# An LSTM and a spectral layer on eight cores: loads reordered, G and M moved into step 2

### Which function is being tuned?

```python
x = x + layernorm(lstm(layernorm(x), w, u, bias))
x = x + layernorm(spectral(layernorm(x), real, imag) + ffn_bias)

def lstm(x, w, u, bias):        # over the 8 steps t of a core
    g = x[t] @ w + bias + h @ u # 512 x 2048 weights: gates I, F, O and C
    c = sigmoid(F) * c + sigmoid(I) * tanh(C)
    h = sigmoid(O) * tanh(c)

def spectral(x, real, imag):    # 512 x 512 complex spectrum
    return real_part(ifft(fft(x) @ (real + 1j * imag)))
```

### Which lines change?

- The queue carries x(0), x(1), w of gate C, w of I, x(2), w of O and F, all of u, x(3), and only then the spectrum, the bases and its edge row. Each half of a weight has a semaphore of its own.
- TensorE: three blank products open banks and six follow (before: one and five); only C's bias is spread ahead of x(0). Three blank products stand behind the turn of x(0). The C products of steps 0 and 1 alternate by chunk of w. The other three biases are spread among the x parts. x(2) is turned by TensorE instead of through DRAM, x2(0) through DRAM instead of by TensorE.
- G is made in step 2 between its h parts F and O, M after the x part (3, F). y(0), y(1), y(2) are made in steps 3, 4 and 5.
- The row fold works in place in the stage tiles; F's and M's raw values lie where their lo parts come. x(5) to x(7) have tiles of their own, loaded once M is done.

```diff
-    X_ORDER = [(0, C), (1, C), (0, I), (0, O), (1, I), (1, F), (1, O)]
+    X_ORDER = [(0, C), (1, C), (0, I), (1, I), (0, O), (1, O), (1, F)]
...
             load_x(0)
+            load_x(1)
             load(("w", C))
-            load_x(1)
             load(("w", I))
+            load_x(2)
             load(("w", O))
+            load(("w", F))
+            for g in U_GATES:
+                load(("u", g))
+            load_x(3)
             load_spectrum(0)
-            sp.dma_start(edge[0:1], spectrum_edge).then_inc(edge_loaded, 16)
-            load(("w", F))
+            write_blocks("h", 1)
+            read_blocks("h", 1)
             load_spectrum(1)
             sp.dma_start(t_hi_raw[:], basis_hi).then_inc(basis_hi_loaded, 16)
             sp.dma_start(t_lo_raw[:], basis_lo).then_inc(basis_lo_loaded, 16)
-            load(("u", C))
-            load_x(2)
-            load(("u", I))
-            load(("u", F))
-            load_x(3)
-            load(("u", O))
-            write_blocks("x", 2)
-            read_blocks("x", 2)
+            load_edge()
+            load_x(4)
+            write_blocks("x", 3)
+            read_blocks("x", 3)
...
+            def c_products(t, k, last=False):
+                bank = psum[:, bank_of(t, C), :]
+                hi, lo = left_hi[t], left_lo[t]
+                wait_split_hi(("w", C), k)
+                add_to(bank, hi[:, k, :], w_hi[C][:, k, :])
+                pe.wait_ge(x_lo_ready, t + 1)
+                add_to(bank, lo[:, k, :], w_hi[C][:, k, :])
+                wait_split(("w", C), k)
+                return add_to(bank, hi[:, k, :], w_lo[C][:, k, :], last=last and t == 0)
...
+                c_products(0, 0)
+                turn_x(1)
+                c_products(0, 1)
+                pe.wait_ge(seeded[C], 1)
+                pe.wait_ge(x_hi_ready, 2)
+                c_products(1, 0)
+                c_products(1, 1)
+                spread_bias(I)
+                c_products(0, 2)
+                c_products(1, 2)
+                c_products(0, 3, last=True).then_inc(x_done, 1)
+                c_products(1, 3, last=True).then_inc(x_done, 1)
...
-            for g in SPREAD_ORDER:
-                spread_bias(g)
+            spread_bias(C)
             pe.wait_ge(ident_ready, 1)
             turn_first_x()
-            first_x_part()
-            x_part(1, C)
+            fill(3)
+            first_c_parts()
+            spread_bias(F)
+            spread_bias(O)
             x_part(0, I)
+            x_part(1, I)
             x_part(0, O)
-            x_part(1, I)
-            x_part(1, F)
+            turn_x(2)
             x_part(1, O)
             turn_h0()
...
+            x_part(1, F)
             for t in range(1, T):
-                h_part(t, C)
-                h_part(t, I)
-                h_part(t, F)
-                if 2 < t <= T - LATE:
-                    feed_forward(t - 1)
+                for g in (C, I, F):
+                    h_part(t, g)
+                if t == 2:
+                    make_g()
                 h_part(t, O)
                 if t < T - 1:
                     x_part(t + 1, C)
-                    if t == 2:
-                        feed_forward(t - 1)
                     x_part(t + 1, I)
                     x_part(t + 1, F)
-                    if t == 1:
-                        turn_x2(0)
+                    if t == 2:
+                        make_m()
+                    if 0 <= t - 3 < EARLY_Y:
+                        feed_forward(t - 3)
                     x_part(t + 1, O)
-                    if t == 1:
-                        feed_forward(0)
...
             for t in range(1, T):
                 last = t == T - 1
                 if 1 < t < T - 1:
                     x_lo(t + 1)
+                if t == 2:
+                    fold_rows(1)
+                    fold_columns(2)
+                    fold_columns(3)
...
                 cell_ic(t)
+                if t == 2:
+                    f_lo_part(2)
+                    f_lo_part(3)
```

More of the change, by code:

```diff
@@ L63, in h_count, with last_x_part @@
         return 4 * (t - 1) + g + 1
+    def last_x_part(t):
+        return max(x_count(t, g) for g in gates_of(t))
     def bank_of(t, g):
-        return F if (t, g) == (0, C) else g
+        return {C: F, I: Y_BANK, O: X2_BANK}[g] if t == 0 else g
     def read_before(t, g):
-        if t == 0 or (t, g) == (1, C):
-            return None
-        return (C, 1) if (t, g) == (1, F) else (g, t - 1 if g == F else t)
+        if t < 2:
+            return (C, 1) if (t, g) == (1, F) else None
+        return g, t - 1 if g == F else t
     def seed_count(t, g):
@@ L99, in build @@
     LATE = 5
+    EARLY_Y = 3
+    H_BANK, X_BANK, X2_BANK, Y_BANK = 4, 5, 6, 7
     with ExitStack() as ctx:
@@ L152, in build @@
         with ExitStack() as loading:
-            stage = [sb(f"stage{r}", [P, KC, 512], F32, loading) for r in range(2)]
             bias_row = sb("bias_row", [4, H], F32, loading)
@@ L157, in build @@
             pick = sb("pick", [4, 4, P], F32R, loading)
+        with ExitStack() as folding_rows:
+            stage = [sb(f"stage{r}", [P, KC, 512], F32, folding_rows) for r in range(2)]
+            real_sum = sb("real_sum", [P, D], F32, folding_rows)
         with ExitStack() as making_g:
@@ L164, in build @@
         x2_lo = [sb(f"x2_lo{i}", [P, KC, P], F32R) for i in range(X2_RING)]
+        y_tile = sb("y_tile", [P, Y_RING, D])
         x_late = sb("x_late", [P, D])
-        y_tile = sb("y_tile", [P, Y_RING, D])
         ffn_bias_all = sb("ffn_bias_all", [P, D])
-        t_hi_raw, t_hi = raw_and_rounded("t_hi", [P, STARTS[-1]])
-        t_lo_raw, t_lo = raw_and_rounded("t_lo", [P, STARTS[-1]])
+        with ExitStack() as transforming:
+            t_hi_raw, t_hi = raw_and_rounded("t_hi", [P, STARTS[-1]], transforming)
+            t_lo_raw, t_lo = raw_and_rounded("t_lo", [P, STARTS[-1]], transforming)
+        x_after = sb("x_after", [P, T - X_FIRST - 1, D])
+        sb("fill_after", [P, 2 * (STARTS[-1] + 4) - (T - X_FIRST - 1) * D])
         with ExitStack() as folding:
             f_hi = sb("f_hi", [P, KC, D], F32R, folding)
-            f_lo = sb("f_lo", [P, KC, D], F32R, folding)
+            f_raw, f_lo = raw_and_rounded("f_lo", [P, KC, D], folding)
         m_hi = sb("m_hi", [P, KC, D], F32R)
-        m_lo = sb("m_lo", [P, KC, D], F32R)
+        m_raw, m_lo = raw_and_rounded("m_lo", [P, KC, D])
         w_hi, w_lo, w_raw = {}, {}, {}
@@ L200, in build @@
             u_raw[g], u_lo[g] = raw_and_rounded(f"u_lo{g}", [P, KC, H])
[L201 to L205, removed]
         u_hi[O] = sb("u_hi_o", [P, KC, H], F32R)
@@ L212, in build @@
         NB = P // BLOCK
-        turned_by_dma = {("x", t) for t in range(2, T)}
+        turned_by_dma = {("x", t) for t in range(3, T)}
         turned_by_dma |= {("h", t) for t in range(1, T - 1)}
-        turned_by_dma |= {("x2", t) for t in range(1, T - 1)}
+        turned_by_dma |= {("x2", t) for t in range(T - 1)}
         tile_of = {"x": xn, "h": h_tile, "x2": x2}
         def blocks_in(kind, t):
-            if (kind, t) == ("x", 2):
-                return gate_c
             return {"x": gate_f, "h": gate_io, "x2": xn2}[kind]
@@ L227, in turns_before @@
             return len([s for s in range(t) if (kind, s) in turned_by_dma])
-        x_ring = [x_tile[:, i] for i in range(X_RING - 1)] + [x_late[:]]
-        x_at = [x_ring[t % X_RING] for t in range(T)]
+        x_at = [x_tile[:, i] for i in range(X_FIRST)] + [x_late[:]] + [x_after[:, i] for i in range(T - X_FIRST - 1)]
         x2_hi_at = [x2_hi[t % X2_RING] for t in range(T - LATE_X2)] + x2_late_hi
@@ L241, in build @@
         first_loaded = [sem(f"first_loaded{k}") for k in range(KC)]
-        weight_loaded = {load: sem(f"loaded_{load[0]}{load[1]}") for load in WEIGHTS[1:]}
+        weight_loaded = {(load, n): sem(f"loaded_{load[0]}{load[1]}_{n}") for load in WEIGHTS[1:]
+                         for n in range(len(pieces(load)))}
         spectrum_loaded = [sem(f"spectrum_loaded{r}") for r in range(2)]
@@ L341, in y_banks @@
             return [(LATE_BANKS[max(0, t - (T - LATE))], slice(0, D))]
[L343 removed]
+        WARM_PRODUCTS = 6
         G_ORDER = (2, 0, 1, 3)
@@ L357, in wait_loaded @@
             else:
-                eng.wait_ge(weight_loaded[load], 16)
+                eng.wait_ge(weight_loaded[load, piece], 16)
         def flat(tile):
@@ L386, in read_blocks, with load_piece, load @@
                         sp.dma_start(place[p * BLOCK:(p + 1) * BLOCK], source[p]).then_inc(landed[kind], 16)
-            def load(load):
-                place = raw_of[load[0]][load[1]]
+            def load_piece(load, n):
+                ks, place = pieces(load)[n], raw_of[load[0]][load[1]]
                 source = (w if load[0] == "w" else u).rearrange("(k p) n -> p k n", p=P)
                 column = COLUMN_OF_GATE[load[1]] * H
[L393 to L399, removed]
```

(303 more changed lines are left out.)

107 lines of the change are left out of this document (30 added, 77 removed).

### Where does the old version spend its time?

The page is one execution under the profiler, slowest core; times in us unless marked ns, Lnnn a source line. Parts: engine busy times, 40 slices in busy tenths (PEclk is TensorE's granted clock), DMA queues, the critical chain, the costliest instruction groups (busy, mean ns, idle before and its releaser), DMA issues.

```text
span 225.5 us, 2760 instructions; the slowest of 8 cores (223.0 to 225.5 us)
## 1 busy us (share of the span) xinstructions
PE 211.0 (94%) x946; PEld 172.5 (76%) x946; DVE 142.5 (63%) x296; ACT 93.4 (41%) x152; POOL 34.8 (15%) x58
## 2 busy tenths in 40 slices
PE   5859999779999999999999999999999999999990
PEld 3537888768888888888888888888888888888880
DVE  3538785998898865790449625943593367126983
ACT  3639493846852228214632155016501651035051
POOL 4010000000022311313004200400040002001273
PEclk9755999999999999999999999999999999999998
DMA  5999999643201142146302360241025102300023
GB/s 110 215 313 335 326 316 336 179 176 81 89 0 47 46 132 57 47 141 158 124 0 85 114 169 9 90 154 35 0 79 168 36 3 93 96 0 0 0 93 140
DMA packets 20424, 25.89 MB, mean 115 GB/s; under 512 B 1973, under 2 KB 11445, under 8 KB 20154
## 3 DMA queue, kind: packets, MB, share of 16 engines
q1 hardware_dynamic: 20258, 25.58, 37.1%
q10 hardware_dynamic: 152, 0.14, 0.2%
HBM read 18.89 MB, written 6.82 MB: 114 GB/s over the span
## 4 chain that ended last, share of the span: by engine, by line
PE 83%; DMA 4%; DVE 4%; POOL 3%; ACT 1%; SPq 1%; issue 1%; POOLq 1%; DVEq 0%
PE psum L487 79%; DMA x_tile<-x 4%; POOL y_late L1320 1%; PE psum L559 1%; PE psum L454 1%; PE psum L561 1%; DVE u_lo_c L993 1%; SPq L397 1%; PE psum L560 1%; POOL y_rstd L1291 1%; DVE x_bn L934 1%; POOLq L101 1%; ACT u_hi_c L709 0%; POOL x_rstd L1291 0%; DVE rows L1127 0%
## 5 line engine op out<-in xcount | busy, mean ns | idle before, releaser
L1291 POOL TENSOR_TENSOR x_rstd<-x_ve,minus_half 128x1 f32<-128x1 f32 x16 | 13.7, 858 | 54.8 <-DVE x_ve L938 54.8
L1291 POOL TENSOR_TENSOR h_rstd<-h_ve,minus_half 128x1 f32<-128x1 f32 x8 | 4.8, 598 | 105.7 <-DVE h_ve L938 105.7
L984 DVE TENSOR_TENSOR left_lo<-xn,left_hi 128x512 fp32r<-128x512 f32 x6 | 4.1, 690 | 24.0 <-ACT left_hi L727 24.0
L735 ACT CAST left_hi<-gate_c 128x512 fp32r<-128x512 f32 x6 | 3.7, 622 | 32.4 <-DMA gate_c<-blocks_h 32.4
L768 ACT COPY psum<-bias_all 128x512 f32<-128x512 f32 x28 | 16.5, 591 | 0.9
L487 PE MATMUL psum<-w_hi,left_hi 128*128 128x512 f32 x60 | 16.6, 393 | 0.0
L487 PE MATMUL psum<-w_hi,left_lo 128*128 128x512 f32 x60 | 16.4, 391 | 0.0
L487 PE MATMUL psum<-w_lo,left_hi 128*128 128x512 f32 x60 | 16.2, 392 | 0.0
L487 PE MATMUL psum<-u_hi,left_hi 128*128 128x512 f32 x56 | 15.1, 392 | 0.0
L487 PE MATMUL psum<-u_lo,left_hi 128*128 128x512 f32 x56 | 15.1, 392 | 0.0
L487 PE MATMUL psum<-u_hi,left_lo 128*128 128x512 f32 x56 | 15.0, 390 | 0.0
(11 more groups left out here) (173 smaller groups left out, 494.4 us busy)
## 6 DMA issues: line engine op xcount, KB each, us to landing
w_lo_raw<-w SPq DMA_DIRECT2D x2, 1024.0 KB, 15.9
stage<-spectrum SPq DMA_DIRECT2D x2, 1024.0 KB, 18.7
u_lo_raw<-u SPq DMA_DIRECT2D x2, 1024.0 KB, 20.6
x_tile<-x SPq DMA_DIRECT2D x7, 256.0 KB, 4.7
xn<-blocks_x SPq DMA_DIRECT2D x24, 64.0 KB, 2.2
blocks_h<-gate_io SPq DMA_DIRECT2D x6, 256.0 KB, 2.0
gate_c<-blocks_h SPq DMA_DIRECT2D x24, 64.0 KB, 2.0
blocks_x<-xn SPq DMA_DIRECT2D x6, 256.0 KB, 2.0
```

The costliest lines, as they stand in the source:

```text
L735: act.copy(*operand_views(left_hi[0], "h", t)).then_inc(h_hi_ready, 1)
L984: dve.tensor_sub(*lo_views(left_lo[side], left_hi[side], "x", t)).then_inc(x_lo_ready, 1)
L1291: pool.tensor_tensor(r[:, t, :], ve[:, t, :], minus_half[:], ALU.pow).then_inc(ready, 1)
```

### How fast was the old version?

| what | us |
|---|---|
| time, median of 3 executions (226.53 to 251.66) | 226.58 |
| the profiled execution's own time | 227.26 |
| its span, slowest core (core 4) | 225.5 |
| spans of the eight cores | 223.0 to 225.5 |
| TensorE busy | 211.0 (94%) |
| VectorE busy | 142.5 (63%) |
| ScalarE busy | 93.4 (41%) |

### What was expected?

TensorE was taken to bound the kernel: x products to 32 us, h(0)'s turn 0.5, G and M 13.7, new waiting 2, the rest 172.0, sum 220.2 us of span; about 0.9 us more as timed gives 221 us, range 215.5 to 226.5.

### What happened to the run time?

The edit cost 4.4% of the run time.

The changed kernel is slower: the ratio to the kernel before is 1.0444, 95% interval 1.041 to 1.0479. It took 236.8 to 237.6 us, against 226.5 to 227.4 us of the kernel before on the same chip.

The account below looks back on a forecast made before the run.

Parts of the forecast that it names:

- the forecast 220.2 us: Whole kernel: predicted span, 32 + 0.5 + 13.7 + 2 + 172.0 us, before the addition for the time as measured.
- the 0.9 us that the prediction added: Whole kernel: the timed result was to exceed the span by about 0.9 us, giving 221 us.
- the price of 2 us "of new waiting before G's second half": Before G's second half: 2 us of new waiting, as the second spectrum half is folded only behind x(3)'s split.
- Its counter-case: Step 2's gates and G: ScalarE and VectorE, waiting for x(3)'s blocks and folded chunks, hold them up 10 us; then 228 us.
- The gain at the start: x products of steps 0 and 1: with x(1) in before w, they end at 32 us, 4.5 us earlier than before.
- The 2 us that the prediction allowed for waits on w and for the low clock: Within the x products' 32 us: 2 us for waits on w and clock still at the low level.
- G and M together, put at 13.7 us: G and M products: they remain at 16.5 - 2.8 = 13.7 us, without their former idle time.
- All that follows, put at 172.0 us: The rest of the kernel, after 53.5 us in the kernel before: stays at 225.5 - 53.5 = 172.0 us.

### Why was the prediction wrong?

The prediction was 221 us, range 215.5 to 226.5, chiefly faster; the kernel took 236.8 to 237.6 us and is 4.4% slower. The side was wrong. Of the 15.7 us by which the slowest core's span of 235.9 us missed the forecast 220.2 us, 11.6 us lie in the waits of G (13.6 us instead of 2) and 4.9 us at the start (the first u product at 37.4 us instead of 32.5 us); G and M themselves and all that follows took 0.8 us less than forecast. The time exceeds the span by 1.7 us, not by the 0.9 us that the prediction added.

**The main cause.** G, now between two h parts of step 2, has to wait for its inputs, and TensorE's clock falls in the waits. In the changed kernel G's stretch, from where the h products ahead of it let it begin to the next h product, took from 67.6 to 87.9 us, 20.2 us. With the same G in the same place, but the second spectrum half and the bases loaded ahead of h(1)'s blocks and the fold put ahead of x(3)'s split, it took 67.95 to 74.58 us, 6.6 us. The 13.6 us between are 8.7 us of waiting (4.2 for a basis, 4.5 for the last part of the folded spectrum) and 4.9 us of products at the clock that each wait left behind: it was 0.50 for 5.2 us and again for 4.5 us, and half of these 9.7 us is lost. With these two edits in order the kernel took 224.5 us, 1.3% less than the kernel before. The fold's edit alone gave 230.1 us, with the wait for the basis left at 3.9 us. The loads' edit alone left the wait for the fold, 3.3 us on one core and 4.8 us on another, and has no time that can be compared.

**The step that failed** is the price of 2 us "of new waiting before G's second half". The prediction did name the fold behind x(3)'s split and the blocks that queue behind spectrum and basis. It did not time them. SyncE's order has the spectrum half and the bases behind the blocks of h(1), which exist only once step 1's cell is through, at 51 us. So the 2.3 MB went out at 56 us, though the queue moved 13 GB/s in 40 to 48 us, and landed just when G was due at 67.6 us, the low basis at 68.0 us. The prediction also left out a whole wait, that for the basis: besides its late load, the edge row of 4 KB came 10.5 us after its issue, and the basis's split stands behind that row's part on ScalarE, so that it was ready only at 71.9 us. And it set no price on the clock. Its counter-case, 10 us for these very waits and 228 us, had the right mechanism and was still too small.

**The gain at the start** was put at 4.5 us, with the x products through at 32 us. It was nothing: the products of steps 0 and 1 and the turns among them ended at 37.4 us, against 36.7 us before. Over all eight cores that point came at 34.7 to 37.4 us, against 32.9 to 36.7 us before (medians 36.7 and 35.0 us), so most cores even lost. Part of the error was to read one core for the kernel: the clock of 0.52 in 8 to 16 us was that of the slowest core, four of eight had 1.00 there, and those with no low stretch up to 32 us had spans only about 2.4 us shorter. The mechanism itself worked as far as it went: on the slowest core the clock was now 1.00 in 8 to 16 us, and the C products ended near 17 us instead of 22.6 us. The lead of 5.7 us was then lost. ScalarE split the first half of gate I's weights behind two bias rows, though it had landed by 14.4 us. TensorE came to I at 19.8 us, after a bias stretch and 1.75 us of waiting, 2.8 us ahead of before. Then the clock was at 0.50, the level of 1.2 GHz, until 26 us, which cost 3 us more, and 48 x products were through at 28.3 us, 28.1 us before. The 2 us that the prediction allowed for waits on w and for the low clock were thus too few. With both halves of this weight split ahead of the bias rows and of gate (0, C), and G's two edits in, no wait and no low stretch were left from 16 to 32 us on any core, the first u product started at 32.4 to 34.9 us, and the kernel took 221.4 us, a ratio of 0.9726.

**What was right.** TensorE does bound the rest. G and M together, put at 13.7 us, took 6.6 + 6.6 us once nothing held them up. All that follows, put at 172.0 us, took 171.6 us in that last kernel (its span of 219.7 us, less 34.9 and 13.2). That it ended at the forecast time is partly luck: its front was 2.4 us worse than forecast, and it had none of the 2 us of waiting. These near-cancelling misses are luck; the price of G and M is not.

**The clock.** In the changed kernel a product of 512 columns started every 0.43 us behind the wait near 20 us, at a granted clock of 0.50, and every 0.23 us from 26 us on, at 1.00. The Trainium skill, "TensorE: Matmul & The Clock Gate", section "HAM oscillation — how this bites in real kernels", describes a kernel whose waits for loads are each followed by products at half clock. The trace agrees: behind G's waits of 4.2 and 4.5 us the clock was 0.50, so that they were paid for a second time, and 8.7 us of waiting cost 13.6 us.

What stays open is the time of the kernel with the loads' edit alone.

### What carries over to other kernels?

When work moves from an idle stretch into the middle of a recurrence, list for each of its inputs when the load is issued and what stands ahead of it in that queue and in each engine's program; a load without dependencies should not stand behind a transfer that waits for computed data. Give a wait of TensorE its second price, the products that may follow at half clock. Having brought operands in earlier, check that their splits come earlier too: here the weight lay ready for four microseconds behind two copies of bias rows.

### What did the runs show of the hardware?

- A load of 4 KB behind 2.3 MB in the same queue landed 10.5 us after its issue (10.1 us in the kernel with the fold moved), and 256 KB of blocks took 8.3 us; with the large loads out of the way the same blocks took 2.1 us.
- Behind waits of 4.2 and 4.5 us the clock was 0.50 for 5.2 and 4.5 us, with TensorE at work throughout.
- A wait of 1.7 us near 19 us stood on all eight cores of the changed kernel. On core 7 the clock fell from 1.00 to 0.50 with it and stayed there until 26 us, though TensorE then worked without a gap. On core 2, with the same program and 1.7 us of wait, the clock was 1.00 in both 16 to 24 and 24 to 32 us. On the other six it was 0.50 to 0.56 in some stretch of 2 us or less between 19.6 and 25 us. So the price of a short wait differs between cores of one execution. Here the core that did not pay it had the shortest span (228.6 us) and core 7 the longest (235.9 us), though their waits in G differ too.
